# Attention scores in six single PSUM banks instead of three double ones

## The edit

Each chunk is one bank of 512 keys, so a tile takes 1 to 4 chunks, and a head has 40 chunks instead of 24. Signals from TensorE, maxima, exponentials and row sums go by these chunks. The maxima and the sums of a tile with more than one chunk are joined by one reduction over up to 4 values. A chunk waits for the exponentials of the chunk six before it.

```diff
 def chunks_of(tile):
-    return 1 if tile < 8 else 2
+    return tile // 4 + 1
-CHUNKS = 24
+CHUNKS = 40
...
+        def sc_bank(n):
+            return sc[n % 6 // 2][:, (n % 2) * 512:(n % 2) * 512 + 512]
...  TensorE, scores
-                    if n >= 3:
-                        pe.wait_ge(s_exp, n - 2)
+                    if n >= 6:
+                        pe.wait_ge(s_exp, n - 5)
...
-                    end = min(keys, (c + 1) * 1024)
-                    for k0 in range(c * 1024, end, 512):
-                        k1 = min(end, k0 + 512)
-                        o = k0 - c * 1024
-                        mm = pe.matmul(sc[n % 3][:, o:o+k1-k0], qT[h % 2][:, tile*128:(tile+1)*128],
-                                       kT[h % 2][:, k0:k1], start=True, stop=(k1 < keys))
+                    end = min(keys, (c + 1) * 512)
+                    mm = pe.matmul(sc_bank(n)[:, 0:end-c*512], qT[h % 2][:, tile*128:(tile+1)*128],
+                                   kT[h % 2][:, c*512:end], start=True, stop=(end < keys))
                     if end == keys:
-                        o = keys - 128 - c * 1024
-                        mm = pe.matmul(sc[n % 3][:, o:o+128], idb[:], maskU[:], start=False, stop=True)
+                        o = keys - 128 - c * 512
+                        mm = pe.matmul(sc_bank(n)[:, o:o+128], idb[:], maskU[:], start=False, stop=True)
                     mm.then_inc(s_mm, 1)
...  VectorE, row_max
-                    for c in range(2):
+                    for c in range(chunks_of(tile)):
                         n = chunk_id(seq, c)
                         dve.wait_ge(s_mm, n + 1)
-                        then_own(dve.tensor_reduce(negm[:, r, c:c+1], sc[n % 3][:, 0:min(1024, keys - 1024 * c)],
+                        then_own(dve.tensor_reduce(negm[:, r, c:c+1], sc_bank(n)[:, 0:min(512, keys - 512 * c)],
                                                    axis=AX.X, op=ALU.max, negate=True))
                     dve.wait_ge(dve_own, own[0])
-                    dve.tensor_tensor(nmx[:, r:r+1], negm[:, r, 0:1], negm[:, r, 1:2], op=ALU.min).then_inc(s_max, 1)
+                    dve.tensor_reduce(nmx[:, r:r+1], negm[:, r, 0:chunks_of(tile)], axis=AX.X,
+                                      op=ALU.min).then_inc(s_max, 1)
...  VectorE, normalize
-                if n == 2:
-                    then_own(dve.tensor_tensor(ssum[:, q:q+1], sums[:, r, 0:1], sums[:, r, 1:2], op=ALU.add))
+                if n > 1:
+                    then_own(dve.tensor_reduce(ssum[:, q:q+1], sums[:, r, 0:n], axis=AX.X, op=ALU.add))
...  ScalarE, exps
-                    w = min(1024, keys - 1024 * c)
-                    act.activation(p_rows(seq)[:, 1024*c:1024*c+w], sc[n % 3][:, 0:w], AF.Exp,
+                    w = min(512, keys - 512 * c)
+                    act.activation(p_rows(seq)[:, 512*c:512*c+w], sc_bank(n)[:, 0:w], AF.Exp,
                                    bias=nmx[:, seq % 4:seq % 4 + 1],
                                    accum_out=sums[:, seq % 4, c:c+1]).then_inc(s_exp, 1)
```

More of the change, by code:

```diff
@@ L313, in build_program @@
         nmr = const("nmr", [128, 2], F32, 8)
-        negm = const("negm", [128, 4, 2], F32, 32)
+        negm = const("negm", [128, 4, 4], F32, 64)
         nmx = const("nmx", [128, 4], F32, 16)
-        sums = const("sums", [128, 4, 2], F32, 32)
+        sums = const("sums", [128, 4, 4], F32, 64)
         ssum = const("ssum", [128, 2], F32, 8)
@@ L564, in row_max @@
                     dve.wait_ge(s_mm, n + 1)
-                    dve.tensor_reduce(nmx[:, r:r+1], sc[n % 3][:, 0:keys], axis=AX.X, op=ALU.max,
+                    dve.tensor_reduce(nmx[:, r:r+1], sc_bank(n)[:, 0:keys], axis=AX.X, op=ALU.max,
                                       negate=True).then_inc(s_max, 1)
                 else:
-                    for c in range(2):
+                    for c in range(chunks_of(tile)):
                         n = chunk_id(seq, c)
                         dve.wait_ge(s_mm, n + 1)
-                        then_own(dve.tensor_reduce(negm[:, r, c:c+1], sc[n % 3][:, 0:min(1024, keys - 1024 * c)],
+                        then_own(dve.tensor_reduce(negm[:, r, c:c+1], sc_bank(n)[:, 0:min(512, keys - 512 * c)],
                                                    axis=AX.X, op=ALU.max, negate=True))
                     dve.wait_ge(dve_own, own[0])
-                    dve.tensor_tensor(nmx[:, r:r+1], negm[:, r, 0:1], negm[:, r, 1:2], op=ALU.min).then_inc(s_max, 1)
+                    dve.tensor_reduce(nmx[:, r:r+1], negm[:, r, 0:chunks_of(tile)], axis=AX.X,
+                                      op=ALU.min).then_inc(s_max, 1)
             def normalize(seq):
```

## The computation

```python
scores = jnp.einsum('bhse,bhme->bhsm', q, k) * scale        # q, k, v from layernorm(x)
scores = jnp.where(causal, jnp.float32(-1000000000.0), scores)
pattern = jax.nn.softmax(scores, axis=-1)
z = jnp.einsum('bhsm,bhme->bhse', pattern, v)
out = jnp.einsum('bhse,hde->bsd', z, W_O)                   # x = x + out
# then x = x + ffn(layernorm(x)): expert = argmax(x @ Wr.T), y = B[e] @ (A[e] @ x) / 64, times its probability
```

## Where the time went without the edit

| | before |
|---|---|
| time, median of 3 | 1392.32 us (1390.77 to 1392.74) |
| profiled execution: time, span of its slowest core | 1388.49 us, 1387.0 us |
| TensorE busy | 1305.1 us (94%) |
| VectorE busy | 758.9 us (55%), 1600 instructions |
| ScalarE busy | 573.5 us (41%), 1218 instructions |
| GpSimd busy | 253.9 us (18%) |
| granted TensorE clock, mean by core | 0.988 to 0.994 |

### Its profile

The page is one execution under the profiler, slowest core; times in us unless marked ns, Lnnn a source line. Parts: engine busy times, 40 slices in busy tenths (PEclk is TensorE's granted clock), DMA queues, the critical chain, the costliest instruction groups (busy, mean ns, idle before and its releaser), DMA issues.

```text
span 1387.0 us, 26133 instructions; the slowest of 8 cores (1375.9 to 1387.0 us)
## 1 busy us (share of the span) xinstructions
PE 1305.1 (94%) x8256; PEld 762.3 (55%) x8256; DVE 758.9 (55%) x1600; ACT 573.5 (41%) x1218; POOL 253.9 (18%) x523
## 2 busy tenths in 40 slices
PE   2997999999999999989999999999789999999998
PEld 2663665566566556646655664565444444444443
DVE  3944546545654655555465556655665445544445
ACT  2543445544554554545455456555543101111010
POOL 2213221111121111212111001100001223233122
PEclk9999999999999999999999999999999999999999
DMA  9909999999999999999898569853985776786863
GB/s 234 305 25 122 112 135 134 132 142 115 140 132 120 137 131 128 119 127 141 117 132 129 98 91 153 132 108 78 186 159 144 155 171 150 135 146 137 154 122 137
DMA packets 396148, 189.47 MB, mean 137 GB/s; under 512 B 329680, under 2 KB 379600, under 8 KB 393968
## 3 DMA queue, kind: packets, MB, share of 16 engines
q1 hardware_dynamic: 345920, 114.74, 49.9%
q0 software_dynamic: 50096, 73.07, 32.6%
HBM read 121.18 MB, written 28.84 MB: 108 GB/s over the span
## 4 chain that ended last, share of the span: by engine, by line
PE 80%; DMA 6%; DVE 5%; ACT 4%; issue 4%; SPq 1%; POOL 0%; DVEq 0%; ACTq 0%; POOLq 0%
PE acc L377 27%; PE sc L439 15%; PE acc L366 14%; PE sc L397 7%; PE acc L414 6%; PE sc L456 4%; DVE negm L571 3%; ACT pbig L739 3%; DMA pT<-pbig 2%; DMA xst<-x 2%; PE acc L476 2%; PE sc L476 2%; DMA wvp<-wv 1%; ACT xnb L705 1%; PE sc L401 1%
## 5 line engine op out<-in xcount | busy, mean ns | idle before, releaser
L377 PE MATMUL acc<-xnT,wqk 128*128 128x512 bf16 x2048 | 465.1, 380 | 2.3 <-ACT zs L727 2.3
L571 DVE TENSOR_REDUCE negm<-sc 128x1 f32<-128x1024 f32 (+7 forms) x256 | 241.7, 985 | 201.4 <-PE sc L397 186.6
L377 PEld LDWEIGHTS acc<-xnT,wqk 128*128 128x128 bf16 x2048 | 196.6, 98 | 223.3 <-issue 7.9
L366 PE MATMUL acc<-wvp,xnT 128*128 128x256 bf16 x2048 | 254.1, 279 | 15.0 <-DMA wvp<-wv 15.0
L739 ACT ACTIVATE pbig<-sc,nmx 128x1024 bf16<-128x1024 f32 (+7 forms) x256 | 234.9, 924 | 73.0 <-DVE nmx L574 72.4
L366 PEld LDWEIGHTS acc<-wvp,xnT 128*128 128x128 bf16 x2048 | 199.0, 100 | 49.0 <-issue 19.8
L439 PE MATMUL sc<-woT,zin 128*128 128x512 bf16 x900 | 204.0, 379 | 0.0
L397 PE MATMUL sc<-kT,qT 128*128 128x512 bf16 (+3 forms) x640 | 161.7, 350 | 17.4 <-ACT pbig L739 14.6
L414 PE MATMUL acc<-pT,vs 128*128 128x256 bf16 x1024 | 135.3, 276 | 11.5 <-DMA pT<-pbig 8.8
L439 PEld LDWEIGHTS sc<-woT,zin 128*128 128x128 bf16 x900 | 87.9, 98 | 105.3
L565 DVE TENSOR_REDUCE nmx<-sc 128x1 f32<-128x256 f32 (+7 forms) x128 | 96.5, 754 | 73.4 <-PE sc L401 73.2
(11 more groups left out here) (81 smaller groups left out, 1108.7 us busy)
## 6 DMA issues: line engine op xcount, KB each, us to landing
xst<-x SPq DMA_DIRECT2D x15, 1024.0 KB, 16.0
out<-xt POOLq DMA_DIRECT2D x60, 256.0 KB, 3.8
xt<-x POOLq DMA_DIRECT2D x52, 256.0 KB, 11.4
woT<-wo POOLq DMA_DIRECT2D x64, 128.0 KB, 6.0
wqk<-wq POOLq DMA_DIRECT2D x60, 128.0 KB, 4.1
zd<-zs SPq DMA_DIRECT2D x120, 64.0 KB, 3.4
wvp<-wv POOLq DMA_DIRECT2D x56, 128.0 KB, 4.4
wqk<-wk POOLq DMA_DIRECT2D x56, 128.0 KB, 3.9
```

The lines of the kernel that those rows point to most:

```text
L366: mm = pe.matmul(acc[b][:, 0:256], xnT[:, j, dc, c:c+128], wvp[:, dc, :], start=(dc == 0), stop=(dc == DC-1))
L377: mm = pe.matmul(acc[b][:, 0:512], wqk[:, n % 3, dc, :], xnT[:, j, dc, :], start=(dc == 0), stop=(dc == DC-1))
L571: then_own(dve.tensor_reduce(negm[:, r, c:c+1], sc[n % 3][:, 0:min(1024, keys - 1024 * c)], axis=AX.X, op=ALU.max, negate=True))
```

## Expected

TensorE was taken to bound the attention steps. 5 to 6 us less buffer waiting against 6 to 7 us more in the last two heads, the rest hidden, gave about +1 us: 1393 us, range 1386 to 1401.

## Measured

Change in run time: +0.46%.

| | before | after |
|---|---|---|
| time, median of 14 runs each | 1391.68 us | 1399.14 us |
| ratio of after to before, 95% interval | | 1.0046 (1.0028 to 1.0063) |
| profiled execution: time, span of its slowest core | 1388.49 us, 1387.0 us | 1396.06 us, 1394.5 us |

The ratio leaves disturbed runs out, the medians don't. The change makes the kernel slower by 0.46%, about 6.4 us (0.0046 x 1391.68).

A forecast was written before the change was run, and what follows sets the result against it.

The forecast's parts named there:

- the slower side: Whole kernel: the case that the change makes it slower, chance 0.35, against 0.30 faster and 0.35 the same.
- ScalarE's price of a split: Exponentials on ScalarE: two of 512 keys instead of one of 1024 cost 0.26 us more, some 67 us over 256 splits.
- The 5 to 6 us of waits that were to go: TensorE's waits for a free score buffer, 14.6 us in all: 5 to 6 us vanish through less waste and earlier release.
- the 6 to 7 us for the last two heads: Last two heads: two splits add about 0.8 us per big tile; some 16 big tiles, half exposed, cost 6 to 7 us.
- two places that had been put at nothing: Middle heads, where added work was to hide under TensorE, and the end after attention, which had no term.
- In the middle heads this hides under TensorE: Middle heads: the added ScalarE and VectorE work costs no time, as TensorE is busy 99.49 of 100 us.
- Price of a split: Each 1024-key chunk made two of 512: 0.26 us more on ScalarE, 0.14 on VectorE; some 67 and 35 us in all.
- The wait for V weights, which was to stay: TensorE's wait for V weights, 15.0 us in the profile before, was to remain unchanged.
- a ring that wastes less: Six score banks, not enlarged: tiles 0 to 3 hold one instead of two, and banks are freed after 512 keys.

## Afterwards

### Why the prediction held in its range and was wrong in its sum

The forecast was 1393 us, +1 us, in a range of 1386 to 1401; measured were 1399.14 us and +0.46% (0.28 to 0.63%), about 6.4 us. The range held; the time ended on the slower side, which had 0.35. That it held is in part luck: of the terms of the sum only ScalarE's price of a split came true. The 5 to 6 us of waits that were to go stayed, the 6 to 7 us for the last two heads were 1.5, and two places that had been put at nothing cost 5.8 us (heads 1 to 13) and 3.0 us (the end, from the last tile's scores on).

**The main cause.** The exponentials per 512 keys take longer per tile, and TensorE waits for what ScalarE does after them. With the exponentials alone split in the kernel before, the time rose by 0.43% (0.21 to 0.65%) and heads 1 to 13, timed by the first score matmul of each head, by 5.6 us of 764.2; the whole change costs 5.8 us there. With the exponentials over two banks at a time again inside the whole change, 1.5 us of the 5.8 are left. The maxima alone split cost nothing that can be measured in the time (-0.07%, -0.28 to +0.13%), and the new ring with maxima and exponentials both over two banks at a time neither (-0.04%, -0.24 to +0.16%).

The mean of the eight cores' spans, over the executions that the ratios use, says the same more finely: 9.3 us longer than before with the exponentials alone split (95% interval 8.0 to 10.5), 1.4 with the maxima alone (0.2 to 2.7), 2.5 with the ring and both over two banks (1.2 to 3.9, 1.6 of it at the end), 2.5 with the exponentials back over two banks inside the whole change (0.9 to 4.0), and some 9.6 with the whole change. So maxima and ring are not quite free, but most of the loss is the exponentials'. By the timelines an odd head from 1 to 11 is 0.62 us longer with the whole change and 0.50 with the exponentials alone split, but 0.04 with the maxima alone, 0.06 with the ring and both over two banks, and 0.10 with the exponentials back over two banks.

One step shows it: tile 14 of an odd head, in the timelines of the slowest cores (start, duration, engine and line, what, idle before). Before:

```profile
420.98 0.97 PE L397 MATMUL sc<-kT,qT 128*128 128x512 bf16 x4
...
421.68 2.22 DVE L571 TENSOR_REDUCE negm<-sc 128x1 f32<-128x1024 f32 x2 [1.57 <-PE sc L397]
...
424.01 0.16 DVE L574 TENSOR_TENSOR nmx<-negm 128x1 f32<-128x1 f32 x1
...
424.32 1.11 ACT L739 ACTIVATE pbig<-sc,nmx 128x1024 bf16<-128x1024 f32 x1
...
425.33 0.19 ACT L739 ACTIVATION_READ_ACCUMULATOR pbig<-sc,nmx 128x1 f32 x1
425.42 1.00 ACT L739 ACTIVATE pbig<-sc,nmx 128x896 bf16<-128x896 f32 x1
426.31 0.20 ACT L739 ACTIVATION_READ_ACCUMULATOR pbig<-sc,nmx 128x1 f32 x1
...
426.40 0.38 ACT L727 ACTIVATE zs<-acc 128x256 bf16<-128x256 f32 x1
...
427.04 3.61 PE L377 MATMUL acc<-xnT,wqk 128*128 128x512 bf16 x16 [0.39 <-ACT zs L727]
```

After:

```profile
422.49 0.97 PE L397 MATMUL sc<-kT,qT 128*128 128x512 bf16 x4
...
422.98 2.35 DVE L571 TENSOR_REDUCE negm<-sc 128x1 f32<-128x512 f32 x4 [0.95 <-PE sc L397]
...
425.44 0.16 DVE L574 TENSOR_REDUCE nmx<-negm 128x1 f32<-128x4 f32 x1
...
425.75 0.69 ACT L740 ACTIVATE pbig<-sc,nmx 128x512 bf16<-128x512 f32 x1
...
426.33 0.19 ACT L740 ACTIVATION_READ_ACCUMULATOR pbig<-sc,nmx 128x1 f32 x1
426.43 0.68 ACT L740 ACTIVATE pbig<-sc,nmx 128x512 bf16<-128x512 f32 x1
...
427.00 0.20 ACT L740 ACTIVATION_READ_ACCUMULATOR pbig<-sc,nmx 128x1 f32 x1
427.09 0.69 ACT L740 ACTIVATE pbig<-sc,nmx 128x512 bf16<-128x512 f32 x1
...
427.66 0.21 ACT L740 ACTIVATION_READ_ACCUMULATOR pbig<-sc,nmx 128x1 f32 x1
427.75 0.59 ACT L740 ACTIVATE pbig<-sc,nmx 128x384 bf16<-128x384 f32 x1
428.22 0.22 ACT L740 ACTIVATION_READ_ACCUMULATOR pbig<-sc,nmx 128x1 f32 x1
428.31 0.40 ACT L728 ACTIVATE zs<-acc 128x256 bf16<-128x256 f32 x1
...
428.96 3.61 PE L380 MATMUL acc<-xnT,wqk 128*128 128x512 bf16 x16 [0.80 <-ACT zs L728]
```

ScalarE needed 2.08 us from its first exponential to the copy of z (424.32 to 426.40) and now needs 2.56 (425.75 to 428.31): four pieces of 0.56 to 0.68 us from start to start instead of two of 1.10 and 0.98. From the first score matmul to the first exponential it is 3.26 us instead of 3.34, so the whole delay is ScalarE's. The copy of z, a product with V, frees an accumulation bank, and the projection behind it waits 0.80 instead of 0.39 us, once in every odd head up to 11. That ScalarE is busy only 45% of the span doesn't help: the copy stands behind the exponentials of its own step. The six odd heads' steps make 3.7 us of the 5.8 (6 x 0.62) and head 12 another 1.7. In head 12 six steps lose 0.25 to 0.7 us each, 2.65 in all, and its first steps gain 1.0. Over the head TensorE waits 4.1 us instead of 2.7 (mean of six cores), mostly for ScalarE's copies of q and k out of their banks (1.1 us, none before); transposed exponentials make 2.1 us (1.9 before) and banks 0.9 (0.8). This was not taken apart further.

**"In the middle heads this hides under TensorE": wrong, and the step that failed.** It was concluded from a busy share of 99.49% in one stretch of 100 us. Even heads below 12 do come out level (+0.03 us on average), but by an exchange: over five of them TensorE waits, on the mean of six cores, 4.5 us more for transposed exponentials, 2.6 less for V weights and 1.1 less for banks. Odd heads lose 0.62 us each, and head 12, which has no V projection in its steps, 1.7.

**Price of a split: right on ScalarE, right on VectorE only by luck.** 0.26 us on ScalarE and 0.14 on VectorE, in all 67 and 35 us, were forecast; ScalarE's busy time rose by 58.6 us and VectorE's by 36.9. In the step shown, two splits cost 0.48 us on ScalarE. Of VectorE's 36.9 us, 19.3 are the 128 additional joining instructions, which had no price in the forecast, and only 16.5 the maxima, 0.06 us a split instead of 0.14: four maxima whose rows add up to 2.60 us (3 x 685 + 548 ns) took 2.35, so successive ones overlap. And this price doesn't reach the tile: its maxima took 2.35 instead of 2.22 us, but began 0.49 instead of 0.70 us after the first score matmul, since the signal comes after 512 keys. So of two prices of the same kind only ScalarE's lengthens the chain, because the exponentials can't start before the last maximum. On the fixed part the Trainium skill, page "VectorE: DVE Perf Modes", section "The TRN2 errata", has a table of cycles from PSUM to SBUF, 172 + elements for ScalarE at 1.2 GHz and 120 + elements for VectorE at 0.96 GHz. By it a split would cost 0.14 us on ScalarE and 0.125 on VectorE (estimates, 172/1.2 and 120/0.96). The rows, taken singly, agree for VectorE (2 x 680 - 1222 = 138 ns), not for this exponential, which has a bias per row and a row sum (2 x 686 - 1111 = 261 ns); by this table the two engines' splits would have cost about the same.

**"5 to 6 us of the 14.6 us of bank waits go": wrong.** Over the eight cores the scores waited 14.8 us for a bank before and 14.9 after. The ring does take up lateness: with the exponentials split and the old ring they waited 23.3 us. But it only moves it. With the exponentials split, the new ring has 8.4 us less of these waits than the old one and 8.2 us more of waits for transposed exponentials (13.6 against 5.4); the wait for the copy of z is there with either (6.2 and 5.6 us, 2.6 before), and heads 1 to 13 take the same (770.0 and 769.8 us). So freeing a bank after 512 keys was worth nothing here. With the exponentials over two banks at a time, which leaves of the ring mainly that tiles 0 to 3 hold one bank, the bank wait is 14.7 us, so that was worth nothing either. The wait for V weights, which was to stay, is 7.0 us on the mean core against 10.7; it also fell to 6.7 with the ring and both over two banks, but not with the exponentials alone over two banks in the new ring (10.1), so its cause is open.

**"6 to 7 us in the last two heads": mis-sized.** They lost 1.5 us up to the last tile's scores, less than the cores of one run differ there (100.2 to 105.5 us before). With the exponentials alone split it was 3.1 us; with them back over two banks inside the change it was 2.4, in a run whose kernel before was 4 us slower too. A cause for this part is not shown.

**The end stage, from the last tile's first scores on, was missed.** The forecast spoke of a ring that wastes less, and not of who uses the banks next. The first pieces of the output projection go to the first double bank. Before, the last tile lay in the other two, and the projection began while its exponentials ran:

```profile
1050.82 3.40 PE L439 MATMUL sc<-woT,zin 128*128 128x512 bf16 x15
...
1051.36 1.11 ACT L739 ACTIVATE pbig<-sc,nmx 128x1024 bf16<-128x1024 f32 x1
...
1052.45 1.11 ACT L739 ACTIVATE pbig<-sc,nmx 128x1024 bf16<-128x1024 f32 x1
```

With the ring, the last tile's four chunks fall in banks 0 to 3, so that the projection waits for the second of its exponentials:

```profile
1055.36 0.68 ACT L740 ACTIVATE pbig<-sc,nmx 128x512 bf16<-128x512 f32 x1
...
1056.02 0.69 ACT L740 ACTIVATE pbig<-sc,nmx 128x512 bf16<-128x512 f32 x1
...
1057.16 4.96 PE L439 MATMUL sc<-woT,zin 128*128 128x512 bf16 x15 [2.18 <-ACT pbig L740]
...
1057.35 0.70 ACT L740 ACTIVATE pbig<-sc,nmx 128x512 bf16<-128x512 f32 x1
```

It waited 2.18 us (2.2 us on each of the eight cores). That its first 15 matmuls took 4.96 us instead of 3.40 makes little of the loss: here the granted clock was 0.93 over 1050 to 1100 us, and on six of the eight cores they took 3.40 us as before. With the projection sent to banks 4 and 5 instead, the wait is gone and this stage took 341.8 us, against 344.4 with the change and 341.5 before.

By the two profiles the stages add up to +5.9 us on the mean core, and to +10.5 without head 0, which was 4.6 us shorter after. The executions decide for the latter, with some 9.6 us on the mean core: so most of head 0's difference belongs to these two profiles and not to the change. With the exponentials alone split it is the same, +9.3 us by the executions, +2.6 with head 0 and +8.1 without by the profile. Why a core takes head 0 in one of two lengths, and why the slowest core lost only 6.4 us, is open.

### What to carry to other kernels

Splitting a chain into smaller pieces pays only on the engine whose start moves forward with it: maxima that begin after the first 512 keys nearly paid for themselves (1.4 us on the mean core), exponentials that must wait for the last maximum only got longer (9.3 us). Measure on the mean core as well as on the slowest, whose time hid the smaller costs here. Read slack from the places where the bounding engine waits for this chain in each kind of step, and from what stands behind the new work in its engine's program order; busy shares of 45% and a stretch of 99% showed neither. And when a ring changes its period, look up which slots its last user leaves occupied and who takes them next.

### What the runs showed of the hardware

An exponential with its row sum is two instructions in ScalarE's rows: the exponential (686 ns for 512 elements, 1111 for 1024) and a read of the accumulator (206 ns for 128x1, mean of 377 in the changed kernel). The read begins about 0.1 us before the exponential's own row ends, and the next exponential about 0.1 us after the read begins, so the read is hidden and pieces of 512 follow each other every 0.66 to 0.68 us. Maxima over 512 elements take 685 ns on the mean over the six banks, against 680 inside double banks before, and those over two neighbouring banks 1221 ns in the ring with pairs, against 1222. Successive maxima overlap: four whose rows add up to 2.60 us took 2.35 us.
